# Second attention of a two-layer Flamingo block: keys projected a step of the pipeline apart from the queries, and two VectorE instructions in other forms

## The diff under test

The projection of the keys becomes a piece of its own. PE does it in step 0, after the turning of x, and the queries and values move from step 1 to step 2. ScalarE takes the keys in step 1 and the queries in step 3, in two 128x256 instructions for one of 128x512. VectorE takes the values in step 3 instead of 2. GpSimd's order becomes block_keys, x_scales, split_piece. A scoring waits for the queries besides the key block. The row maximum is written negated by the reduction itself, and `norm_x` becomes a scalar_tensor_tensor with the scale as a broadcast tensor. The set of PE's instructions is the same.

```diff
+            def project_k(b):
+                reach(pe, s["q_ready"], b)
+                project(b, 2, wk, ctxp).then_inc(s["k_projected"], 1)
+
+            def project_q(b):
+                reach(pe, s["k_ready"], b + 1)
                 pe.wait_ge(x_low, b + 1)
+                project(b, 0, wq, xT).then_inc(s["q_projected"], 1)
...
             def score(b, u, c):
                 n = n_of(b, c)
+                if c == 0:
+                    pe.wait_ge(s["q_ready"], b + 1)
...
                 if ahead and c == 0:
                     turn_x(b + 1, 1 - u)
-                if ahead and c == 1:
-                    project_qk(b + 1)
+                    project_k(b + 1)
+                if ahead and c == 2:
+                    project_q(b + 1)
                     project_v(b + 1)
...
+            def take_k(b, u):
+                reach(act, s["kblock_ready"], b * 2 - 2)
+                act.wait_ge(s["k_projected"], b + 1)
+                nc.scalar.activation(qk[:, u, 2:4, :], bqk[:, 2:4, :], ACT.Copy, scale=1.0 / WS).then_inc(s["k_ready"], 1)
+
+            def take_q(b, u):
                 reach(act, s["scored"], n_of(b, -NCH))
-                act.wait_ge(s["qk_projected"], b + 1)
-                nc.scalar.activation(qk[:, u], bqk[:], ACT.Copy, scale=1.0 / WS).then_inc(s["qk_ready"], 1)
+                act.wait_ge(s["q_projected"], b + 1)
+                nc.scalar.activation(qk[:, u, 0:2, :], bqk[:, 0:2, :], ACT.Copy, scale=1.0 / WS).then_inc(s["q_ready"], 1)
...
-                if ahead and c == 2:
-                    take_qk(b + 1, 1 - u)
+                if ahead and c == 1:
+                    take_k(b + 1, 1 - u)
+                if ahead and c == 3:
+                    take_q(b + 1, 1 - u)
...
-                nc.vector.tensor_reduce(top[:], sc[:, t], AX, ALU.max).then_inc(s["top_found"], 1)
-                dve.wait_ge(s["top_found"], n + 1)
-                nc.vector.tensor_scalar(ntop[:, t, :], top[:], -1.0, None, ALU.mult).then_inc(s["ntop_ready"], 1)
+                nc.vector.tensor_reduce(ntop[:, t, :], sc[:, t], AX, ALU.max, negate=True).then_inc(s["ntop_ready"], 1)
...
-                nc.vector.tensor_scalar(xn[:, u, :], x[:, b, :], xmv[:, u, 0:1], xrs[:, u, :],
-                                        ALU.subtract, ALU.mult).then_inc(x_normed, 1)
+                nc.vector.scalar_tensor_tensor(out=xn[:, u, :], in0=x[:, b, :], scalar=xmv[:, u, 0:1],
+                                               in1=xrs[:, u, :].broadcast_to([P, D]), op0=ALU.subtract,
+                                               op1=ALU.mult).then_inc(x_normed, 1)
...
-                if ahead and c == 2:
+                if ahead and c == 3:
                     take_v(b + 1, 1 - u)
...
+                block_keys(i * 2, 0)
                 x_scales(i * 2 + 1, 1)
-                keys_and_piece(i, 0)
+                split_piece(i, 0)
+                block_keys(i * 2 + 1, 1)
                 x_scales(i * 2 + 2, 0)
-                keys_and_piece(i, 1)
+                split_piece(i, 1)
```

More of the change, by code:

```diff
@@ L1584, in attention1 @@
         sc = m.sb("l1_sc", [P, 2, 4, S], F32)
-        top = m.sb("l1_top", [P, 4], F32)
         ntop = m.sb("l1_ntop", [P, 2, 4], F32)
@@ L1613, in attention1 @@
         x_turned, x_high, x_low = m.sem("l1_x_turned"), m.sem("l1_x_high"), m.sem("l1_x_low")
-        names = ("qk_projected", "v_projected", "qk_ready", "v_ready", "kblock_ready", "scored", "sc_ready", "top_found",
+        names = ("q_projected", "k_projected", "v_projected", "q_ready", "k_ready", "v_ready", "kblock_ready", "scored", "sc_ready",
                  "ntop_ready", "exp_done", "p_turned", "pT_ready", "o_ready", "rtotal_ready", "on_ready", "on_turned",
@@ L1654, in turn_x, with project @@
                 done.then_inc(x_turned, 1)
-            def project_qk(b):
-                reach(pe, s["qk_ready"], b)
+            def project_k(b):
[3 more added lines that the diff above has]
+                reach(pe, s["k_ready"], b + 1)
                 pe.wait_ge(x_low, b + 1)
-                for t in range(4):
-                    w, moving = (wq, xT) if t < 2 else (wk, ctxp)
+                project(b, 0, wq, xT).then_inc(s["q_projected"], 1)
+            def project(b, first, w, moving):
+                for t in range(2):
                     terms = [(k, a, c) for k in range(KT) for a, c in ((0, 0), (1, 0), (0, 1))]
                     for i, (k, a, c) in enumerate(terms):
-                        done = nc.tensor.matmul(bqk[:, t, :], w[c][:, k, (t % 2) * P:(t % 2 + 1) * P],
+                        done = nc.tensor.matmul(bqk[:, first + t, :], w[c][:, k, t * P:(t + 1) * P],
                                                 moving[a][:, k, b, :], start=(i == 0), stop=(i == len(terms) - 1))
-                done.then_inc(s["qk_projected"], 1)
+                return done
             def project_v(b):
@@ L1729, in step @@
                     done.then_inc(s["on_turned"], 1)
+            pe.wait_ge(small_low, len(small))
+            project_k(0)
             turn_x(0, 0)
-            pe.wait_ge(small_low, len(small))
-            project_qk(0)
+            project_q(0)
             project_v(0)
@@ L1740, in _ @@
         def _(act):
-            def take_qk(b, u):
+            def take_k(b, u):
[3 more added lines that the diff above has]
+            def take_q(b, u):
                 reach(act, s["scored"], n_of(b, -NCH))
-                act.wait_ge(s["qk_projected"], b + 1)
-                nc.scalar.activation(qk[:, u], bqk[:], ACT.Copy, scale=1.0 / WS).then_inc(s["qk_ready"], 1)
+                act.wait_ge(s["q_projected"], b + 1)
+                nc.scalar.activation(qk[:, u, 0:2, :], bqk[:, 0:2, :], ACT.Copy, scale=1.0 / WS).then_inc(s["q_ready"], 1)
             def take_high(b):
@@ L1786, in _ @@
                 at += n
+            take_k(0, 0)
             take_high(0)
-            take_qk(0, 0)
+            take_q(0, 0)
             pipeline(act, step)
@@ L1910, in block_keys @@
                 reach(pool, s["scored"], n_of(b, -NCH))
-                pool.wait_ge(s["qk_ready"], b + 1)
+                pool.wait_ge(s["k_ready"], b + 1)
                 for t in range(2):
@@ L1932, in x_scales @@
                 nc.gpsimd.tensor_tensor(xrs[:, u, :], xve[:], r["half"][:, 0:1], ALU.pow).then_inc(x_rs, 1)
-            def keys_and_piece(i, u):
-                block_keys(i * 2 + u, u)
-                split_piece(i, u)
             nc.gpsimd.memset(r["ones16"][:], 1.0)
@@ L1941, in _ @@
                                     ALU.mult).then_inc(mask_ready, 1)
+            block_keys(0, 0)
             x_scales(0, 0)
             x_scales(1, 1)
-            keys_and_piece(0, 0)
+            split_piece(0, 0)
+            block_keys(1, 1)
             x_scales(2, 0)
-            keys_and_piece(0, 1)
+            split_piece(0, 1)
             with pool.Fori(1, B // 2 - 1) as i:
+                block_keys(i * 2, 0)
                 x_scales(i * 2 + 1, 1)
-                keys_and_piece(i, 0)
+                split_piece(i, 0)
+                block_keys(i * 2 + 1, 1)
                 x_scales(i * 2 + 2, 0)
-                keys_and_piece(i, 1)
+                split_piece(i, 1)
+            block_keys(B - 2, 0)
             x_scales(B - 1, 1)
-            keys_and_piece(B // 2 - 1, 0)
-            keys_and_piece(B // 2 - 1, 1)
+            split_piece(B // 2 - 1, 0)
+            block_keys(B - 1, 1)
+            split_piece(B // 2 - 1, 1)
         @block.sync
```

## The program it belongs to

```python
Q = (query @ Wq).reshape(b, q_len, G, Hpg, dh)
K = (key @ Wk).reshape(b, kv_len, G, dh)
V = (value @ Wv).reshape(b, kv_len, G, dh)
Q = Q / math.sqrt(dh)
scores = jnp.einsum('bqghd,bkgd->bghqk', Q, K)
scores = scores + m * rel[None, None, None]
scores = jnp.where(mask[:, None, None, None, :], scores, neg)
w = jax.nn.softmax(scores, axis=-1)
out = jnp.einsum('bghqk,bkgd->bqghd', w, V)
...
x = x + jnp.tanh(g_xattn[1]) * _L1_xattn_ref(_layernorm(x, axis=-1), ctx_2048, ctx_2048, ...)
```

## Where the time went without the edit

| | |
|---|---|
| median of 3 runs | 1800.53 us (1798.42 to 1800.6) |
| the profiled execution | 1802.05 us, of which 1800.0 us are the span of the trace |
| busy in the span | PE 1563.1, PEld 1211.1, DVE 1303.6, ACT 1050.5, POOL 808.3 us |
| mean granted PE clock | 0.923 |
| second attention, 1207 to 1526 us of the span | PE busy 283.52, DVE 196.86, ACT 158.48, POOL 134.05 us of 319.00; granted clock 0.77 |

### Profiler output for the unedited kernel

One profiled execution on the slowest core, in us unless ns is written; L12 is line 12 of the kernel. 1 busy time (PEld: TensorE's weight loads), 2 busy tenths in 40 slices (PEclk: granted clock), 3 DMA queues, 4 the chain that ended last, 5 costly groups with the idle time before them and its releaser, 6 DMA issues. The chain is left out here.

```text
span 1800.0 us, 40411 instructions
## 1 busy us (share of the span) xinstructions
PE 1563.1 (87%) x11666; PEld 1211.1 (67%) x11666; DVE 1303.6 (72%) x4791; ACT 1050.5 (58%) x3228; POOL 808.3 (45%) x1254
## 2 busy tenths in 40 slices
PE   0499999999999999996788799949988889599998
PEld 0388898888888988895444577725666666355554
DVE  5589999999999999996675466636666665544444
ACT  4578888888888888885434355524445545222222
POOL 0766666666666666663057444434334433000000
PEclk9999999999999999999699899975787887599999
DMA  7594200000000000000146344431111100000000
GB/s 282 166 204 108 49 0 0 0 0 0 0 0 0 0 0 0 0 1 17 62 133 194 110 125 123 127 131 45 39 48 38 45 26 0 3 1 12 12 12 12
DMA packets 75226, 95.58 MB, mean 53 GB/s; under 512 B 32138, under 2 KB 60298, under 8 KB 73606
## 3 DMA queue, kind: packets, MB, share of 16 engines
q1 hardware_dynamic: 68278, 75.53, 14.7%
q0 software_dynamic: 6864, 19.01, 2.9%
HBM read 62.74 MB, written 40.43 MB: 57 GB/s over the span
## 5 line engine op out<-in xcount | busy, mean ns | idle before, releaser
L673 ACT ACTIVATE prob<-bS,ntop 128x128 f32<-128x128 f32 x512 | 181.5, 369 | 48.5 <-DVE ntop L480 48.5
L577 POOL TENSOR_TENSOR rs<-ve,half 128x6 f32<-128x6 f32 x128 | 177.4, 1386 | 0.0
L453 DVE TENSOR_SCALAR qn<-qn,mv,rs 128x128 f32<-128x128 f32 x512 | 146.1, 348 | 6.3 <-POOL rs L577 4.7
L1764 ACT ACTIVATE l_prob<-l_sc,l_ntop 128x128 f32<-128x128 f32 x256 | 99.6, 390 | 86.1 <-DVE l_ntop L1811 83.5
L324 PE MATMUL bS<-kT,qT 128*128 128x128 f32 x1024 | 138.4, 279 | 13.2 <-ACT prob L673 13.0
L585 POOL TENSOR_SCALAR kv<-kv,rs,nb 128x128 f32<-128x128 f32 x256 | 132.1, 521 | 27.5 <-POOL nb L580 27.5
L300 PE MATMUL bq<-w,xq 128*128 128x256 f16 x1024 | 134.3, 275 | 6.7 <-DVE xq L425 6.7
L324 PEld LDWEIGHTS bS<-kT,qT 128*128 128x128 f32 x1024 | 126.1, 194 | 16.8 <-issue 14.3
L644 ACT ACTIVATE qT<-bqT,vecs 128x256 f32<-128x256 f32 x256 | 135.0, 596 | 3.4 <-PE bqT L284 3.4
L341 PE MATMUL bO<-pT,kv 128*128 128x256 f32 x512 | 132.2, 381 | 1.9 <-ACT pT L657 1.9
L574 POOL TENSOR_TENSOR ve<-mv,eps 128x6 f32<-128x6 f32 x128 | 34.9, 273 | 219.9 <-DVE mv L446 219.9
(11 more groups left out here) (296 smaller groups left out, 4500.3 us busy)
## 6 DMA issues: line engine op xcount, KB each, us to landing
f_xblk<-by_slot SPq DMA_DIRECT2D x79, 132.0 KB, 2.1
by_slot<-zeros SPq DMA_DIRECT2D x1, 10112.0 KB, 35.5
l_back<-by_pick SPq DMA_DIRECT2D x16, 512.0 KB, 3.5
f_wstage<-by_expert SPq DMA_DIRECT2D x16, 480.0 KB, 3.8
l_piece<-in_f_w SPq DMA_DIRECT2D x16, 312.0 KB, 2.9
wo_stage<-in_wproj SPq DMA_DIRECT2D x8, 512.0 KB, 4.1
by_expert<-in_f_w SPq DMA_DIRECT2D x18, 128.0 KB, 2.8
x<-in_x SPq DMA_DIRECT2D x1, 2048.0 KB, 8.6
```

The costliest lines, as they stand in the source:

```text
L453: done = nc.vector.tensor_scalar(qn[:, off % 4, h, :], qn[:, off % 4, h, :], mv[:, t, h, 0:1], rs[:, t, h:h + 1], ALU.subtract, ALU.mult)
L577: nc.gpsimd.tensor_tensor(rs[:, t, :], ve[:], r["half"][:, 0:6], ALU.pow).then_inc(rs_ready, 1)
L673: done = nc.scalar.activation(prob[:, t, h, :], bS[:, h, :], ACT.Exp, bias=ntop[:, t, h:h + 1], scale=SCALE, accum_out=total[:, t, h:h + 1])
L1764: done = nc.scalar.activation(prob[:, t, h, :], sc[:, t, h, :], ACT.Exp, bias=ntop[:, t, h:h + 1], accum_out=total[:, u, 4 * c + h:4 * c + ...
```

## Timing with the edit

New time over old: 0.9669, so faster.

The changed kernel takes 1738.88 us (median of 4 runs, 1736.7 to 1745.11) against 1799.47 us (4 runs, 1798.38 to 1800.6): 0.9669 of the time before, 95% interval 0.9642 to 0.9695. The forecast was 1732 us in a range of 1712 to 1762. The profiled execution took 1739.79 us, with a span of 1738.1 us and a mean granted clock of 0.939.

The account below looks back on a forecast made before the run. PE, partly through its low clock, was held to be bound by a circle through scale and key block. Savings of 55 (twelve periods), 8.5, 0.7, 4 and 0 made 68 us: 1732 us, range 1712 to 1762.

Parts of the forecast that it names:

- The old circle: Second attention before, each batch: scores 0 and 1, projections, score 2, bias, maximum, moments, scale, key block; period 19.6 us.
- The new circle: Changed second attention, from queries ready to queries ready, with additions held up by GpSimd: 14.95 us, taken as 15.0.
- the floor that PE sets: PE's own work for one batch of the second attention at 2.4 GHz: 13.5 us.
- The clock: PE in the second attention: 2.4 GHz most of the time after the change, granted clock above 0.9.
- The other ends: Savings outside the twelve periods: slow first period 8.5 us, last 0.7, batch 0 4, start 0.
- The negated maximum: VectorE, each step: the separate negation goes, 64 times, 0.17 us and hand-over where free, 0.95 where GpSimd worked; mostly slack.
- norm_x: VectorE's new form is still held up by GpSimd, between 0.5 and 1.5 + 0.3 us, and costs nothing.
- The early keys: Keys projected in step 0, blocked in step 1: with GpSimd's new order, the wait for key blocks goes.
- The one of the clock: Rival: PE's clock falls behind the wait for queries; period 16 to 18.5 us, 1745 to 1780 us; chance 0.22.
- Slower: Rival: PE at 1.2 GHz throughout, some 24.5 us a batch, about 1860 us; chance 0.04.
- no change: Rival: score 0 waits for queries as long as for keys, 1.9 us; within 0.2% of 1800.5 us; chance 0.02.
- PE bound: Rival: additions don't meet the key blocks as laid out; period 13.5 us, 1700 to 1720 us; chance 0.17.

Follow-up runs that it names:

- e9: e1 with GpSimd's key blocks put ahead of the next batch's scale, projections and copies as in the kernel before: 1728.98 us, ratio 0.9609.
- e1: The kernel before with only the two new VectorE forms (negating reduction, new norm_x), old schedule: 1780.64 us, ratio 0.9900.
- e5: The changed kernel with ScalarE copying the queries early, in step 2 ahead of the exponentials: 1705.06 us, ratio 0.9491.
- e6: The changed kernel with both additions into x of a step behind that step's maximum on VectorE: 1712.94 us, ratio 0.9522.
- e7: The changed kernel with both edits, queries copied early (e5) and additions late (e6): 1703.43 us, ratio 0.9479.
- e8: The changed kernel with the output's transposes done five times over, filling PE's wait for the queries: 1719.83 us, ratio 0.9564.
- e2: The changed kernel with both old VectorE forms (separate negation, old norm_x), so the schedule alone: 1754.4 us, ratio 0.9746.
- e3: The changed kernel with norm_x in the old tensor_scalar form: 1730.95 us, ratio 0.9619.
- e12: e7 with the maximum and its negation as two instructions again: 1735.33 us, ratio 0.9644.
- e11: e7 with norm_x in the old tensor_scalar form: 1705.48 us, ratio 0.9481.
- e4: The changed kernel with GpSimd's old order, the next batch's scales ahead of the key blocks: 1731.73 us, ratio 0.9625.

## Looking back

### Why the prediction was right, and where it was not

*What bounded the kernel.* Right. The old circle ran through the moments and the scale to the key block. e9 opens it by the order on GpSimd alone and gains 52 us over e1.

*The new circle.* Right in each link, and 0.5 to 0.6 us too long: 14.95 us forecast, 14.32 and 14.46 measured. The second addition of step 1 ended 0.28 us behind the key blocks to the hundredth, PE waited for the queries, and no longer for l_kblock. The first addition of step 0 was held up by 0.6 us, not 1.2: the pieces end 3.1 us behind the queries, not 3.6. PE's wait was therefore 0.76 us and not 1.4. e5 and e6 each take one link out, and the period falls to the floor that PE sets, forecast as 13.5 and measured as 13.3 to 13.66 in e6 and e7, and 13.6 on the mean of a pair in e5.

*The clock.* This is the term that was mis-sized. "A shorter wait than 1.91 us, and PE otherwise without a gap, speaks for 2.4 GHz most of the time": the wait was shorter still than I had reckoned, and the clock fell all the same, behind three of the eight waits in the twelve periods (0.80, 0.80 and 0.82 us; not behind the others, among them 0.88, 0.76 and 0.82). The five long periods are 20 us above the circle of 14.4 us, and the twelve, with the short last one, 12 x 1.5 = 18 us, where I had set a period of 15.0 for both; the 0.9 us between 15.0 and 15.9 are the 11 us by which the twelve periods fell short of the forecast. The stage's granted clock was 0.85, not above 0.9. e8 shows that the wait was the cause; why one wait brings the clock down and another of the same length doesn't stays open. The circle laid too long (12 x 0.6 = 7 us) made up for part of the clock priced too low, and that is luck: with the circle right and the clock at nothing the forecast would have been some 7 us lower still.

*The other ends.* The start and batch 0 gave 5.65 us for 4, the first period 9.46 for 8.5, the last 3.4 for 0.7. That last one I had taken as a whole circle, though nothing is prepared ahead in it.

*The negated maximum.* "It now costs nothing to negate" is right for the kernel after; what the separate negation costs was set at 0.17 us and a hand-over, "but most steps have slack", and this is wrong. In the new schedule it costs 23 us (e2 against e3) to 30 (e12 against e7), the clock that falls with it included; at full clock it is 0.8 to 1.1 us a period. In the old schedule both forms together gave 18 us (e1). The sum did not suffer: the new circle was added up without it, and the old one was measured and not added up. But a reader would have taken the schedule for the whole cause.

*norm_x.* Right: the new form stands for GpSimd as the old one did (0.75 us at 1337.91), and neither is late (e3, e11). The rule of the Trainium skill (SBUF — State Buffer, section Who interferes with whom), that two SBUF inputs are enough to contend, agrees with the additions, 1.40 us beside the key blocks and 0.50 elsewhere.

*The early keys.* The prediction took them as a part of the gain. Beside the order on GpSimd they add nothing that the runs show: with them the order on GpSimd is not needed (e4), with the order they are not (e9), and they bring the key blocks beside the additions, and the queries behind the exponentials. Both changes together end where either of them does, near 14.4 us. The prediction never laid a circle for one without the other.

*The rivals.* The one of the clock came in part, but its price was summed wrongly: a period of 16 to 18.5 us saves 12 x 1.1 to 12 x 3.6 us, 13 to 43 before the ends, and not 29 to 50 with them. Slower, no change and PE bound did not, and PE bound is where e5 to e7 are.

### What to carry to other kernels

Lay the whole circle of a pipeline for each part of a change alone, and not only for all of it: here two of its parts did the same work, and one call moved did as much as both. A VectorE instruction of 0.17 us that stands until a GpSimd instruction ends (0.97 us in e12) is not priced by its own time but by what stands behind it, so count such instructions against the gaps between GpSimd's. And a short wait of PE can be worth closing even where other engines set the pace, by other work if need be: here the clock behind it cost 19 us (e8), and the period at full clock was no longer for the added work.

### What the runs showed of the hardware

PE's clock fell to 1.2 GHz behind a wait of 0.80 us, in a batch in which PE had no other gap (timeline of the changed kernel, PE):

```profile
1277.16 1.10 PE L1688 MATMUL l_bS<-l_kblock,l_qk 128*128 128x512 f32 x2
...
1281.04 1.93 PE L1688 MATMUL l_bS<-l_kblock,l_qk 128*128 128x512 f32 x2 [0.80 <-ACT l_qk L1758]
```

The same two matmuls take 1.10 us ahead of the wait and 1.93 behind it. Read in stretches of 1 us, the granted clock is 1.00 through the wait itself, 0.61 from 1281 to 1282 us, and then 0.50 until 1315 us, although PE had no gap in all of that: 78 matmuls in 19.00 us in the window shown above. A wait of 0.88 us in the same trace, before 1252.26 us, had no fall behind it. The stage at 1.2 GHz keeps PE busy by its clock alone, 25.35 us for a batch. I had thought of such a state only as a rival for the whole kernel.

Between two GpSimd instructions that follow at once, one waiting VectorE instruction got in, and no second, in the batches looked at: in the changed kernel and in e7 one addition, in e12 the negation, with both additions left standing behind it. The two key blocks take 3.93 us together where an addition gets in, and 3.75 where only the negation does (e12). That the addition is what makes them longer is inferred from the two lengths; no run tests it by itself.
